# A decoder layer on eight cores: scan units of one tile by eight states, drive inputs made on GpSimd, and a new order of loads and steps

**Trace summary.** How to read it: one execution, slowest core, us unless ns; L and a number is a source line. 1 busy time by engine, 2 the same in 40 slices (tenths; PEclk the granted TensorE clock), 3 DMA queues, 4 the chain that set the end, 5 groups by cost and what they waited for, 6 DMA issues and landing times.

```text
span 186.9 us, 3108 instructions; the slowest of 8 cores (180.0 to 186.9 us)
## 1 busy us (share of the span) xinstructions
PE 165.9 (89%) x1102; PEld 136.2 (73%) x1102; DVE 134.9 (72%) x183; ACT 114.6 (61%) x361; POOL 100.3 (54%) x67
## 2 busy tenths in 40 slices
PE   6999999399899988779899886998999989899983
PEld 6899899399699978779888872572745647366761
DVE  0645544225285699999999999989999998244564
ACT  2444223022665899989999979996989870122141
POOL 1000110020105757978998979789799999930000
PEclk9999999889965799999999997999999999999998
DMA  5999999994039999999998883786220000000003
GB/s 140 267 320 327 335 332 212 372 311 178 6 81 261 340 357 357 286 236 191 215 219 199 293 297 136 237 271 48 100 38 3 0 0 0 4 0 0 0 4 98
DMA packets 9691, 33.03 MB, mean 177 GB/s; under 512 B 1444, under 2 KB 1924, under 8 KB 9483
## 3 DMA queue, kind: packets, MB, share of 16 engines
q1 hardware_dynamic: 9164, 32.28, 59.7%
q10 hardware_dynamic: 512, 0.56, 1.0%
HBM read 32.36 MB, written 0.47 MB: 176 GB/s over the span
## 4 chain that ended last, share of the span: by engine, by line
PE 21%; POOL 17%; DVE 10%; issue 5%; ACT 1%; DVEq 0%; POOLq 0%
POOL h L364 12%; PE shared L632 7%; PE y L536 5%; POOL drv L352 4%; DVE h L862 3%; PE decay L722 3%; PE decay L536 2%; DVE drv L851 2%; PE y L735 1%; DVE res L965 1%; PE decay L746 1%; DVE u L821 1%; PE shared L735 1%; PE u L735 1%; ACT e_s L518 1%
## 5 line engine op out<-in xcount | busy, mean ns | idle before, releaser
L457 ACT ACTIVATE decay<-dt,a_neg 128x111 f32<-128x111 f32 x256 | 73.6, 346 | 6.2 <-DVE h L862 5.9
L364 POOL TENSOR_TENSOR h<-h,bc_all 128x896 f32<-128x896 f32 x31 | 65.6, 2129 | 21.3 <-DVE h L862 11.5
L862 DVE TENSOR_TENSOR_SCAN h<-decay,drv 128x896 f32<-128x896 f32 x32 | 63.9, 2009 | 3.7 <-ACT decay L457 3.1
L553 PE MATMUL shared<-xnT,wr 128*128 128x112 f32 x256 | 35.2, 295 | 0.4 <-DVE dt L811 0.3
L553 PE MATMUL decay<-xnT,wr 128*128 128x112 f32 x256 | 31.9, 284 | 3.5 <-DMA wr<-w_in 3.5
L553 PEld LDWEIGHTS shared<-xnT,wr 128*128 128x128 f32 x256 | 33.4, 210 | 1.2 <-DVE dt L811 0.9
L553 PEld LDWEIGHTS decay<-xnT,wr 128*128 128x128 f32 x256 | 30.9, 200 | 3.8 <-issue 3.4
L632 PE MATMUL shared<-wr,v 128*112 128x512 f32 x64 | 31.6, 620 | 1.7 <-DVE sg L826 1.7
L536 PE MATMUL y<-ident,h 128*112 128x128 f32 x240 | 30.3, 274 | 1.5 <-POOL h L364 1.2
L787 DVE SCALAR_TENSOR_TENSOR xs<-decay,cst,xs 128x111 f32<-128x111 f32 (+2 forms) x48 | 15.9, 332 | 21.1 <-ACT xs L405 19.9
L536 PEld LDWEIGHTS y<-ident,h 128*112 128x112 f32 x240 | 26.5, 134 | 5.2 <-POOL h L364 3.8
(11 more groups left out here) (129 smaller groups left out, 148.7 us busy)
## 6 DMA issues: line engine op xcount, KB each, us to landing
wr<-w_in SPq DMA_DIRECT2D x32, 512.0 KB, 15.0
wr<-w_out SPq DMA_DIRECT2D x16, 512.0 KB, 16.4
kv<-ctx SPq DMA_DIRECT2D x1, 1500.0 KB
kT<-ctx_t SPq DMA_DIRECT2D x1, 1500.0 KB, 35.6
bc_all<-bc_rows SPq DMA_DIRECT2D x3, 448.0 KB, 6.8
wx<-w_x SPq DMA_DIRECT2D x1, 768.0 KB, 15.8
wdt<-w_dt SPq DMA_DIRECT2D x1, 520.0 KB
rw<-w_router SPq DMA_DIRECT2D x1, 256.0 KB, 10.9
```

What stands on the lines that cost most here:

```text
L364: pool.tensor_tensor(hc, hc, by_state(q, 1), ALU.mult).then_inc(hc_done, 1)
L457: ins = act.activation(decay[q % DECAYS][:, r, 1:L], dt[:, tile, 1:L], ACT.Exp, scale=a_neg[:, tile, n:n + 1])
L553: last = pe.matmul(o, lhsT=w[:, k * P:(k + 1) * P], rhs=xnT[:, k, :], start=(k == 0), stop=(k == NK - 1))
L862: dve.tensor_tensor_scan(h[:, q % STATES, :, :].rearrange("p r t -> p (r t)"), D[q % DECAYS][:, 0:RUNS * L], drv[:, q % DRIVES, :, :].rear ...
```

**Starting point.**

| | before |
|---|---|
| time, median of 3 runs | 185.98 us (185.41 to 187.18) |
| span of the profiled execution, slowest core | 186.9 us |
| spans of its 8 cores | 180.0 to 186.9 us |
| busy: PE, DVE, ACT, POOL | 165.9, 134.9, 114.6, 100.3 us |
| first matmul of the first x tile starts | 8.58 us |
| first scan starts, last scan ends | 54.75, 155.16 us |

**Reference program.**

```python
def reference(x, ctx, ...):                      # x (8, 112, 1024), ctx (8, 375, 1024), float32
    x = x + mamba(layernorm(x))
    x = x + softmax_attention(layernorm(x), ctx) # keys and values are ctx
    x = x + router_mix(layernorm(x))             # 64 experts, top 8, a bias row for each
    return x

def mamba(hs):                                   # D_IN = 2048, N = 16 states, K = 4, R = 64
    x, gate = split(hs @ W_in.T)
    x = silu(conv_b + sum(conv_w[:, j] * shifted(x, j) for j in range(4)))
    ts, B, C = (rms_forward(p) for p in split(x @ W_x.T))     # 64, 16, 16 columns
    dt = softplus(ts @ W_dt.T + b_dt)
    A = -exp(A_log)
    state = 0                                    # (2048, 16)
    for t in range(112):
        state = exp(dt[t, :, None] * A) * state + (dt[t] * x[t])[:, None] * B[t]
        y[t] = (state * C[t]).sum(-1)
    return ((y + x * D) * silu(gate)) @ W_out.T
```

**Patch.**

- A unit is one tile by 8 states. Of each pair of tiles come first the two units of states 0 to 7, then the two of 8 to 15. B and C lie in separate halves of their tile; C of the states 4 to 7, and B and C of 8 to 15, come by DMA, the rest from PSUM: two copies of B on VectorE, one of C on ScalarE.
- The products dt * x of all but the first two tiles are made by GpSimd, and ScalarE copies them to the PSUM tile that VectorE's drives read. VectorE's own are left for the first two tiles, which GpSimd makes too. GpSimd's eight drives are those of units 1, 4, 10, 14, 15, 18, 24 and 26 (before 3, 7, 11, ... 31).
- Decays read the step sizes in SBUF, as FAR = 8 equals RUNS; the copy of step sizes to PSUM and what reads it is not built.
- x comes in 4 loads of one queue, with moments for each quarter; the constants come after the first weight tile of the same queue, the ssm weights after tile 11 (before: tile 6), the step size weights after tile 15, as 64 rows and 1 row (before: after tile 11, 65 rows at once). The ssm products begin at tile 12 (before: 6). 12 warm-up matmuls for 18.
- The last scan writes to PSUM, and the last products read it there. TensorE's and ScalarE's orders have steps of a quarter of a unit, gate and output tiles come in halves, and the order of nearly everything beside the scans is new.

```diff
...
 ST = 2
-NU = 4
+NU = 8
+CHUNK = 4
 SUBS = NI // ST
-UPS = NS // NU
+UPS = ST * NS // NU
 UNITS = SUBS * UPS
...
-RUNS = NU * ST
+RUNS = NU
 LAST = UNITS - UPS
 GROUPS = SUBS + 1
-LAG = 2
+STEPS = (0, 0.25, 0.5, 0.75)
+TAIL = 4
 DECAYS, DRIVES, STATES = 2, 3, 4
+FAR = 8
 SLOTS = 11
...
-SSM_FROM = 6
+SSM_FROM = 12
...
-GATE_TILES = {2: [4], 3: [5], 5: [6, 7], 6: [8], 8: [9], 9: [10], 10: [11], 12: [12], 13: [13], 14: [14], 15: [15]}
-DT_PE = {0: 1, 3: 2, 8: 3, 13: 4}
-OUT_TILES = {17: [0], 18: [1, 2], 19: [3], 21: [4], 22: [5], 23: [6], 25: [7, 8], 26: [9], 27: [10], 29: [11], 31: [12]}
-BACK_PE = {5.5: 0, 9.5: 1, 13.5: 2, 18: 3, 22: 4, 25.5: 5, 29.5: 6}
-LATE_SUMS = [6, 10, 14, 15, 18, 19, 22, 26, 27, 31]
-SOFT_ACT = {0.5: 1, 3.5: 2, 8.5: 3, 13.5: 4}
-LOG_ACT = {1: 1, 5.5: 2, 9.5: 3, 15: 4}
-GATE_ACT = {1.5: 0, 7: 1, 11.5: 2, 16: 3}
-ROWS_ACT = {6: 0, 9.5: 1, 13.5: 2, 17: 3, 21.5: 4, 25.5: 5, 29: 6}
-POOL_DRIVES = {1: 3, **{UPS * s: UPS * s + UPS - 1 for s in range(1, SUBS)}}
-BY_POOL = sorted(POOL_DRIVES.values())
-POOL_PAIRS = sorted({q // UPS for q in BY_POOL})
-KMEAN_ACT = {19.5: 0, 20.5: 1, 23.5: 2}
-STEP_DVE = {2.5: 1, 7: 2, 12.5: 3, 17: 4}
-DRIVE_DVE = {3: 1, 7: 2, 15: 3, 22: 4}
-GATE_DVE = {3: 0, 8: 1, 13: 2, 17.5: 3}
-GATED_DVE = {7: 0, 11.5: 1, 15: 2, 19: 3, 23: 4, 27: 5, 30.5: 6}
+WARM_UP = 12
+GATE_PE = {0: [4, 5], 0.25: [6, 7], 0.75: [8], 2: [9, 10, 11], 2.5: [12], 3.75: [13], 5.25: [14, 15, 16, 17, 18, 19], 9.75: [20, 21, 22, 23], 11: [24], 11.5: [25], 11.75: [26], 12.5: [27], 12.75: [28], 14.25: [29], 14.5: [30, 31]}
+DT_PE = {0.25: 1, 2.25: 2, 9.25: 3, 12.25: 4}
+OUT_PE = {16: [0], 16.5: [1], 17: [2], 18.5: [3], 19.75: [4], 20: [5, 6], 21: [7], 21.25: [8, 9], 21.75: [10], 22.5: [11], 22.75: [12], 23: [13], 24: [14], 24.25: [15], 24.75: [16], 26: [17], 26.75: [18], 27: [19], 28: [20], 28.5: [21], 29.5: [22], 30.25: [23], 30.75: [24], 31.5: [25], 32: [26], 33: [27], 34.75: [28], 35: [29], 35.75: [30, 31]}
+BACK_PE = {6: 0, 9.5: 1, 13.75: 2, 16.75: 3, 22: 4, 26.5: 5, 29: 6, 33.75: 7, 35: 8}
+SUM_PE = {1: 0, 2.25: 1, 4.5: 2, 5.25: 3, 6: 4, 6.5: 5, 7.25: 6, 9.25: 7, 10.75: 8, 11.5: 9, 12: 10, 12.5: 11, 14.5: 12, 15.5: 13, 15.75: 14, 16.5: 15, 17.5: 16, 18.25: 17, 19.5: 18, 21: 19, 23: 20, 24: 21, 24.25: 22, 26: 23, 27.25: 24, 27.75: 25, 28: 26, 28.25: 27, 29.75: 28, 31.75: 29, 34: 30, 34.5: 31}
+SOFT_ACT = {0.75: 1, 4.25: 2, 10.5: 3, 14.5: 4}
+LOG_ACT = {1: 1, 4.5: 2, 10.75: 3, 16.25: 4}
+GATE_ACT = {2.25: 0, 6: 1, 11.25: 2, 16.25: 3}
+ROWS_ACT = {5.25: 0, 10: 1, 14.5: 2, 17.25: 3, 21.25: 4, 26.25: 5, 29.25: 6, 30.75: 7}
+FIRST_POOL = 1
+POOL_DRIVES = {q - 3: q for q in (4, 10, 14, 15, 18, 24, 26)}
+BY_POOL = [FIRST_POOL, *sorted(POOL_DRIVES.values())]
+INPUT_POOL = {0: 1, 4: 2, 11: 3, 17: 4}
+KMEAN_ACT = {19.5: 0, 20.75: 1, 29.5: 2}
+STEP_DVE = {2: 1, 5.5: 2, 12: 3, 17: 4}
+U_ACT = {3: 1, 6: 2, 13.5: 3, 22.75: 4}
+GATE_DVE = {3: 0, 7.5: 1, 13: 2, 17.5: 3}
+GATED_DVE = {7.5: 0, 11.5: 1, 15.5: 2, 18.5: 3, 23: 4, 27.5: 5, 30: 6, 32: 7}
...
-        def run_of(q, r):
-            if q < LAST:
-                return ST * (q // UPS) + r % ST, NU * (q % UPS) + r // ST
-            return NI - ST + (q - LAST) // 2, RUNS * ((q - LAST) % 2) + r
+        def tile_of(q):
+            return ST * (q // UPS) + (q % ST if q < LAST else (q - LAST) // ST)
+        def first_state(q):
+            return NU * (q % UPS // ST if q < LAST else q % ST)
+        def near(q):
+            return q % UPS < ST or q >= LAST
...
-            n0 = run_of(q, 0)[1]
-            if q < LAST:
-                return bc_all[:, n0:n0 + NU, s, :].unsqueeze(2).to_broadcast([P, NU, ST, L])
-            return bc_all[:, n0:n0 + RUNS, s, :]
-        def by_tile(q, pair):
-            if q < LAST:
-                return pair.unsqueeze(1).to_broadcast([P, NU, ST, L])
-            i = run_of(q, 0)[0] % ST
...
-            return pair[:, i:i + 1, :].to_broadcast([P, RUNS, L])
-        def shaped(q, runs):
-            return runs.rearrange("p (n i) t -> p n i t", i=ST) if q < LAST else runs
+            n0 = first_state(q)
+            return bc_all[:, s, n0:n0 + NU, :]
+        def state_rows(s, c):
+            return bc_all[:, s, c * CHUNK:(c + 1) * CHUNK, :].rearrange("p n t -> p (n t)")
+        def by_tile(q, tiles):
+            i = tile_of(q) % GT
+            return tiles[:, i:i + 1, :].to_broadcast([P, RUNS, L])
...
+            for p in range(4):
+                sp.dma_start(quarter(rows, p), quarter(x, p)).then_inc(x_in[p], 16)
             for n in range(len(USES)):
                 load_tile(n)
-                if n == SSM_FROM:
+                if n == 0:
+                    sp.dma_start(cst[:, :], consts).then_inc(const_in, 16)
+                if n == SSM_FROM - 1:
                     sp.dma_start(wx[:, :, :], w_x).then_inc(wx_in, 16)
-                if n == 11:
-                    sp.dma_start(wdt[:, :], w_dt).then_inc(wdt_in, 16)
+                if n == NI - 1:
+                    sp.dma_start(mean_w[:, :], means).then_inc(mean_in, 16)
+                    sp.dma_start(wdt[0:R, :], w_dt[0:R, :]).then_inc(wdt_in, 16)
+                    sp.dma_start(wdt[R:R + 1, :], w_dt[R:R + 1, :]).then_inc(wdt_in, 16)
                 if n == BC_AT:
                     sp.wait_ge(bc_ready, 1)
-                    sp.dma_start(bc_rows.rearrange("n (s t) -> (n s) t", s=2), bc[R:SSM, :]).then_inc(bc_stored, 16)
+                    sp.dma_start(bc_rows, bc[R:SSM, :]).then_inc(bc_stored, 16)
                     sp.wait_ge(bc_stored, 16)
-                    for c in range(1, UPS):
-                        part = bc_rows[c * NU:(c + 1) * NU, :].rearrange("n f -> (n f)")
-                        sp.dma_start(bc_all[:, c * NU:(c + 1) * NU, :, :].rearrange("p n s t -> p (n s t)"),
-                                     part.partition_broadcast(P)).then_inc(bc_in[c - 1], 16)
+                    load_states(1, CHUNK, NU).then_inc(c1_in, 16)
+                    load_states(0, NU, NS).then_inc(b2_in, 16)
+                    load_states(1, NU, NS).then_inc(c2_in, 16)
                 if n == CONTEXT_AT:
...
-            def pool_inputs(s):
-                at = POOL_PAIRS.index(s)
-                pool.wait_ge(dt_ready, dt_part(ST * s) + 1)
-                if at >= 2:
-                    pool.wait_ge(pool_drive, len([q for q in BY_POOL if q // UPS <= POOL_PAIRS[at - 2]]))
-                tiles = slice(ST * s, ST * (s + 1))
-                pool.tensor_tensor(u_pool[:, at % 2, :, :], dt[:, tiles, :], xs[:, tiles, :], ALU.mult).then_inc(pool_input, 1)
+            def pool_inputs(p):
+                first, end = DT_PARTS[p]
+                pool.wait_ge(dt_ready, p + 1)
+                if p >= 3:
+                    pool.wait_ge(u_ready, p - 1)
+                    pool.wait_ge(pool_drive, len([q for q in BY_POOL if tile_of(q) < first - GT]))
+                pool.tensor_tensor(u_pool[:, first // GT % 2, first % GT:first % GT + end - first, :], dt[:, first:end, :],
+                                   xs[:, first:end, :], ALU.mult).then_inc(pool_input, 1)
...
-                at = POOL_PAIRS.index(q // UPS)
-                if q < UPS:
-                    pool.wait_ge(bc_in[q - 1], 16)
-                pool.wait_ge(pool_input, at + 1)
-                pool.wait_ge(scan_done, q - DRIVES + 1)
-                pool.tensor_tensor(shaped(q, drv[:, q % DRIVES, :, :]), by_tile(q, u_pool[:, at % 2, :, :]),
+                tile = tile_of(q)
+                if q < ST:
+                    pool.wait_ge(b0_copied, 1)
+                    pool.wait_ge(b1_copied, 1)
+                elif q < UPS:
+                    pool.wait_ge(b2_in, 16)
+                pool.wait_ge(pool_input, dt_part(tile) + 1)
+                if q >= DRIVES:
+                    pool.wait_ge(scan_done, q - DRIVES + 1)
+                pool.tensor_tensor(drv[:, q % DRIVES, :, :], by_tile(q, u_pool[:, tile // GT % 2, :, :]),
                                    by_state(q, 0), ALU.mult).then_inc(pool_drive, 1)
+            pool_inputs(0)
+            drive(FIRST_POOL)
             for q in range(UNITS - 1):
-                if q in POOL_DRIVES and BY_POOL.index(POOL_DRIVES[q]) == len([d for d in BY_POOL if d // UPS < POOL_DRIVES[q] // UPS]):
-                    pool_inputs(POOL_DRIVES[q] // UPS)
                 if q == 0:
-                    pool.wait_ge(bc_copied, 2)
-                elif q < UPS:
-                    pool.wait_ge(bc_in[q - 1], 16)
+                    pool.wait_ge(c0_copied, 1)
+                    pool.wait_ge(c1_in, 16)
+                elif q == ST:
+                    pool.wait_ge(c2_in, 16)
                 pool.wait_ge(scan_done, q + 1)
-                hc = shaped(q, h[:, q % STATES, :, :])
+                hc = h[:, q % STATES, :, :]
                 pool.tensor_tensor(hc, hc, by_state(q, 1), ALU.mult).then_inc(hc_done, 1)
+                if q in INPUT_POOL:
+                    pool_inputs(INPUT_POOL[q])
                 if q in POOL_DRIVES:
...
```

(152 more changed lines are left out.)

44 lines of the change are left out of this document (17 added, 27 removed).

**Predicted.** The prediction took TensorE's weight wait to lie on the path and VectorE, busy 92.92 of 95.40 us, to lead the scan stage, with ScalarE and GpSimd close. 186.0 - 3.7 - 3 - 0.7 + 0.6 = 179.2 us, range 175 to 184.

**After the run.** Change in run time: +0.66%.

The changed kernel took 187.04 us (median of 20 runs, 186.03 to 188.75) and the kernel before 186.75 us beside it. The ratio is 1.0066, 95% interval 1.0039 to 1.0093. The forecast of 179.2 us (175 to 184) missed: the change gained nothing.

The account below looks back on a forecast made before the run.

Parts of the forecast that it names:

- The scan stage: First to last scan: VectorE loses about 5.1 us of work; engines then need about 88, 87, 84 us; 3 us counted.
- The loads: Projection stage: sending the step size weights after the x tiles removes TensorE's wait before tile 12; 3.7 us counted.
- its 4.8 us: Projection stage: TensorE's 3.2 us wait before tile 12 plus 1.6 us for the slow tile behind it.
- The new start: Before the first drive: four x loads and two copies of B on VectorE may cost 0.6 us.
- The end: Last products: 2.79 us from SBUF should nearly halve with state in PSUM; output tiles fill TensorE, so 0.7 us counted.
- The other side: Scan stage: step size waits, late sums, ScalarE last, lower clock cost 9 us, for 188; slower by over 1%: 0.06.

**Why the prediction was wrong.**

The forecast was a fall from 186.0 to 179.2 us. Measured were 187.04 against 186.75 us, a ratio of 1.007 (1.004 to 1.009), and 0.988 (0.978 to 0.999) in a later session, in which the experiments were made.

**The main cause: in the scan stage VectorE now waits for longer than the moved work had kept it busy.** The stage is the stretch from the first to the last scan. VectorE was busy 5.1 us less in it, as forecast (91.4 for 96.5 us), but it stood still for 6.8 us (median of 8 cores; 7.4 in a second profile) where it had stood still for 0.36, and the stage grew from 94.9 to 96.1 us (96.95). The new order of the work makes half of these waits or more:

- Kernel before, with its old order and only the weight loads changed: stage 95.3 us, VectorE idle 0.7.
- Old order, only the products dt * x moved: stage 92.9 us, idle 3.5 (two cores). Even here the move brought only 2.0 of its 5 us, as ScalarE's copies came late.
- Changed kernel, products back on VectorE: stage 102.2 us, idle 6.3, time 1.025 times that of the kernel before.
- Changed kernel as it is: stage 96.95 us, idle 7.4, time 0.988.

So the new order costs 6.9 us with the products on VectorE (5.6 of it idle time, 1.4 a busier VectorE) and 3 to 4 us with them moved (96.1 or 96.95 against 92.9). "Order" here includes the new units, the halves and GpSimd's other drives, which no run took apart. What was left of the gain is about that of the loads, and in the first comparison that was eaten as well.

Step by step:

1. **The scan stage, forecast -3 us.** VectorE's saving was right. The step that failed is the one from busy sums to time: the forecast set 88, 87 and 84 us of work on three engines side by side and allowed 2 us for their waiting for one another. VectorE in fact stood still for 6.8 us in the median and for 9.5 of 100.9 us on the slowest core, and the stage grew from 94.9 to 96.1 us in the median; the worst was 98.4 us before and 99.0 now. The forecast had also read its sums from a window that began 5 us behind the first scan of the slowest core, and so left out a stretch at a granted clock of 0.50 in which VectorE already stood still for 2.0 us. The sums left out where in each fixed order a late thing stands ahead of one that is ready:
   - The drive of unit 2 waited 2.87 us on the slowest core (0.9 to 3.0 by core) for B of the states 8 to 15, ahead of a scan that was ready. Scan 1 came 5.90 us behind scan 0 (3.11 before), the next step sizes came late, and TensorE stood still for 4.32 us. With scan 1 ahead of that drive that wait was gone and the stage 0.9 to 1.7 us shorter, but the time stayed within the noise.
   - ScalarE's copy of the sums stood behind decays that waited for a scan. TensorE waited 2.91 us, then made 32 matmul groups in 6.25 us at a mean granted clock of 0.58 where 3.74 us is their time at 1.00, and a scan ended up waiting 3.34 us. The three cores with 6.2 us or more here are the three with the longest stages (98.4 to 99.0 us). With scan 1 moved as above and the copy a quarter of a unit earlier, six of eight cores made the groups in 3.74 us, and the scan waited 0.7 to 0.8 us on them.
   - The last mean of the keys was asked for at unit 29.5 instead of 23.5. Its broadcast held GpSimd's centring of the keys for up to 7 us and lengthened the part behind the last scan from 31.6 to as much as 34.7 us, mostly on cores that were early. With the mean back at unit 23.5 that part was 31.5 to 31.7 us on all cores. Alone this brought no time, as the slowest core's stage (99.6 us) set the end.

   With all three mended the kernel took 0.990 of the kernel before, about 2 us less than the changed one (184.75 to 185.42 against 187.04 to 187.49). The stage was still 95.8 us, with VectorE idle for 6.0. So they explain only a part. What is left is mostly 7 to 9 waits of VectorE for ScalarE's decays, 4.85 us in sum; why those come late stays open.
2. **The loads, forecast -3.7 us.** The mechanism held: with only the step size weights sent later and in two loads, the old kernel took 0.987 (0.980 to 0.995) of its time, and every x tile took 1.95 us. The size held as far as the runs tell: in the old order the loads brought about 2.1 us at the first scan (52.85 to 50.75) and 2.5 us of time, in the changed kernel, with the old loads put back, 3.3 us at the first scan and about 5 us of time. Only 1.25 us showed in the first comparison (52.85 to 51.6), since the other changes at the start took some of it. The way to the number was weak all the same: its 4.8 us were read from the slowest core, which waited longest for weights, 3.5 us in all. Of the other cores two waited over 2 us (3.2 and 2.4) and five 1.5 us or less. That 3.7 came out in the middle is in part luck.
3. **The new start, forecast +0.6 us.** With only the step size loads changed, the first scan of the old kernel starts at 50.75 us; in the changed kernel it starts at 51.6 and 52.1 us. The other changes at the start thus cost about 1 us. TensorE waited for the first weight tiles, 0.77, 0.63 and 0.20 us on one core, as they are now issued behind x.
4. **The end, forecast -0.7 us.** The last products did fall from 2.79 to 1.16 us with the state in PSUM, even more than the half that was assumed. But the part behind the last scan went from 31.8 to 31.6 us where the mean of the keys was not late: 0.2 us. TensorE's output tiles follow one another almost without a gap there, which is the likely reason; no run tested it.
5. **The other side.** The forecast's strongest way to a slower kernel was 188 us: fixed orders waiting for step sizes, late sums holding back scans, ScalarE last at most units, a lower clock. The kind is close to what happened, the cost was not 9 us: VectorE's largest wait was for ScalarE's decays (4.8 us), step sizes and sums held TensorE for 4.3 and 3.9 us, and the clock in the stage was 0.93 instead of 0.98. Slower by over 1% was given 0.06, and within 1%, where the first comparison lies, 0.07. The order had been rewritten nearly whole, and that alone should have widened the range.

Not settled: why the kernel before took 186.75 us in the median in the first comparison and from 186.8 to 190.3 us in the later groups, which shared one chip, while the changed one kept its time. Longer waits for weights would fit, as the loads were worth more there, but the kernel before was profiled only in the first comparison.

**What to carry to other kernels.**

When work moves off the busiest engine, its saving is only an upper bound. Walk through the fixed order of each engine and look for an instruction that waits for something slow (a DMA, another engine's slot) and stands ahead of one that is ready. Put what waits behind, and ask for a load long before its use. Read a wait, and the idle time of the busiest engine, on all cores before counting it in full, and where a change replaces the whole order, charge for the order itself.
